# A graph network's last attention layer: residual and output bias stored early, products added by an accumulating DMA

**Profile.** One profiled execution on the slowest core, in us unless ns is written; L12 is line 12 of the kernel. 1 busy time (PEld: TensorE's weight loads), 2 busy tenths in 40 slices (PEclk: granted clock), 3 DMA queues, 4 the chain that ended last, 5 costly groups with the idle time before them and its releaser, 6 DMA issues. The chain is left out here.

```text
span 5457.6 us, 108793 instructions
## 1 busy us (share of the span) xinstructions
PE 5041.5 (92%) x24194; PEld 3588.1 (66%) x24194; DVE 4698.7 (86%) x14482; ACT 1975.4 (36%) x6836; POOL 1695.5 (31%) x1610
## 2 busy tenths in 40 slices
PE   4999799999899999989999979999999889999999
PEld 3777577777677777756666645555555557666666
DVE  7998699999899999968888867777777679999998
ACT  2565355555455555521111122222222222222222
POOL 0001444444254444445555400000000044344432
PEclk9999799999999999989999989999999989999999
DMA  4666455555445555457777745555555477777775
GB/s 133 208 220 202 128 158 157 158 157 158 134 145 158 157 157 158 154 166 241 241 241 241 226 152 182 172 181 174 178 177 176 157 245 250 247 247 251 251 249 181
DMA packets 927321, 1032.64 MB, mean 189 GB/s; under 512 B 77432, under 2 KB 844320, under 8 KB 927144
## 3 DMA queue, kind: packets, MB, share of 16 engines
q1 hardware_dynamic: 838376, 897.74, 50.7%
q0 software_dynamic: 88768, 133.02, 8.2%
HBM read 743.14 MB, written 418.35 MB: 213 GB/s over the span
## 5 line engine op out<-in xcount | busy, mean ns | idle before, releaser
L1085 POOL DMA_INDIRECT kept_rows<-table,gat_place x784 | 812.7, 1037 | 935.7 <-DVE gat_mean L1167 633.8
L1887 PE MATMUL qkv_product<-w_qkv,qkv_hidden_t 128*128 128x256 f32 (+1 forms) x3136 | 1081.1, 488 | 0.0
L1956 POOL DMA_INDIRECT kept_rows<-kv_table,dot_place x392 | 426.0, 1087 | 1846.7 <-DVE dot_place L2028 1255.0
L1282 PE MATMUL gat_p_next<-kept_w_gat,gat_mean_t 128*128 128x280 f32 x3136 | 881.6, 404 | 0.0
L1887 PEld LDWEIGHTS qkv_product<-w_qkv,qkv_hidden_t 128*128 128x128 f32 x3136 | 565.9, 190 | 232.0 <-issue 188.4
L1282 PEld LDWEIGHTS gat_p_next<-kept_w_gat,gat_mean_t 128*128 128x128 f32 x3136 | 577.8, 190 | 151.1 <-DVE gat_mean_t L1174 41.1
L1778 DVE TENSOR_TENSOR qkv_rows<-qkv_product,b_qkv_row 128x256 f32<-128x256 f32 (+1 forms) x784 | 399.9, 552 | 274.8 <-PE qkv_product L1887 272.0
L1421 POOL DMA_INDIRECT kept_rows<-table,gat_place x392 | 427.2, 1090 | 379.2 <-DVE gat_x_rows L1507 175.0
L1264 PE MATMUL gat_p_sum<-kept_rows,gat_onehot 128*128 128x264 f32 x1568 | 504.7, 404 | 20.0 <-DVE kept_rows L1151 3.1
L1347 ACT COPY gat_out_rows<-gat_p_next 128x264 f32<-128x264 f32 x784 | 296.5, 378 | 606.0 <-PE gat_p_next L1282 606.0
L1338 ACT ACTIVATE gat_mean_t<-gat_p_mean,kept_b_col 128x128 f32<-128x128 f32 x1568 | 494.3, 371 | 52.0 <-PE gat_p_mean L1273 45.5
(11 more groups left out here) (258 smaller groups left out, 9537.6 us busy)
## 6 DMA issues: line engine op xcount, KB each, us to landing
kept_rows<-table SPq DMA_DIRECT2D x168, 896.0 KB, 5.3
table<-gat_out_rows SPq DMA_DIRECT2D x112, 924.0 KB, 4.3
kv_table<-qkv_rows SPq DMA_DIRECT2D x56, 1792.0 KB, 9.4
table<-order_rows_out SPq DMA_DIRECT2D x56, 924.0 KB, 4.3
q_table<-qkv_rows SPq DMA_DIRECT2D x56, 924.0 KB, 4.3
dot_q_rows<-q_table SPq DMA_DIRECT2D x56, 924.0 KB, 9.0
x<-gat_x_rows SPq DMA_DIRECT2D x56, 896.0 KB, 5.0
dot_own_v<-kv_table SPq DMA_DIRECT2D x56, 896.0 KB, 9.8
```

The lines of the kernel that those rows point to most:

```text
L1085: pool.indirect_dma_start(rows[:, a.s, b, 0, :], None, table_in, bass.IndirectOffsetOnAxis(place[:, a.s, b:b + 1], 0), bounds_check=N - 1, ...
L1282: last = nc.tensor.matmul(p_next[q][:, 0:WCOLS], mean_t[:, ring(a, b), c, :], k.w_gat[:, layer + 1, c, :], start=(c == 0), stop=(c == 1))
L1887: last = nc.tensor.matmul(product[m][out][:, 0:cols], hidden_t[:, r, c, :], w[:, c, :], start=(c == 0), stop=(c == 1))
L1956: pool.indirect_dma_start(rows[:, a.s, b, 0:KV], None, kv_table, bass.IndirectOffsetOnAxis(place[:, a.s, b:b + 1], 0), bounds_check=N - 1, ...
```

**Old kernel.**

- median of 3 runs: 5464.52 us (5459.02 to 5469.26)
- profiled execution, its own time: 5459.3 us
- its span in the trace: 5457.6 us
- TensorE matmul (PE) busy: 5041.5 us (92%)
- VectorE (DVE) busy: 4698.7 us (86%)
- ScalarE (ACT) busy: 1975.4 us (36%)
- GpSimd (POOL) busy: 1695.5 us (31%)
- moved by DMA: 1032.64 MB, mean 189 GB/s

**Task.**

```python
h = jnp.maximum(_layernorm(x, axis=-1), 0.0)          # x: the first block's result, "x2" in the kernel
q = (h @ Wq.T + bq).reshape(N, HEAD_DIM, HEADS) * scaling
k = (h @ Wk.T + bk).reshape(N, HEAD_DIM, HEADS)
v = (h @ Wv.T + bv).reshape(N, HEAD_DIM, HEADS)
s = jnp.einsum('edh,edh->eh', q[row], k[col])
...                                                   # softmax of s over the edges of a row: attn
out = jax.ops.segment_sum(attn[:, None, :] * v[col], row, num_segments=N)
x = x + (out.reshape(N, -1) @ Wo.T + bo)              # the output
```

**Modification.**

`project` gets a second output. When a batch of x2 has been loaded for the normalisation, GpSimd adds the output bias to it and SyncE stores the sum to the output tensor. A slot of loaded rows is now also held until GpSimd has read it. In `dot_layer` x2 is no longer loaded, TensorE no longer adds the bias by a third matmul, and `finish` moves from VectorE to ScalarE as a copy of `p_next` into a buffer four batches deep; GpSimd then issues a DMA that adds this buffer to the output in HBM. Its gathers of batch a+4 are issued ahead of the accumulation of batch a. Some buffers move to memory that is free at the time (`q_rows`, `x_rows`), and some semaphores become shared ones.

```diff
@@ project
             def load(a, last=False):
                 sp.wait_ge(hid, a.i * BATCH)
+                sp.sem_inc(passed, 1)
+                sp.wait_ge(added, a.i + 1)
                 load_nodes(sp, x, xin[:, a.s], a.i, loaded[a.s], last and not padded)
+            def store_more(a, last=False):
+                sp.wait_ge(added, a.i + (RP + 1))
+                m = TAIL_FULL
...
+                    v = x_more[bass.ds(a.i * (BATCH * P), BATCH * P), :].rearrange("(b p) f -> p b f", p=P)
+                    sp.dma_start(v[:, 0:m, :], x_rows[:, a.q, 0:m, :]).then_inc(more_stored[a.q], 16)
+                    sp.dma_start(v[:, m:BATCH, :], x_rows[:, a.q, m:BATCH, :]).then_inc(more_stored[a.q], 16)
...
+        @block.gpsimd
+        def _(pool):
+            def add_more(a):
+                pool.wait_ge(loaded[a.s], (a.round + 1) * 32)
+                pool.wait_ge(more_stored[a.q], a.pairs * 32)
+                pool.tensor_tensor(x_rows[:, a.q], xin[:, a.s], more.unsqueeze(1).to_broadcast([P, BATCH, F]),
+                                   ALU.add).then_inc(added, 1)
...
@@ dot_layer, GpSimd
+            def store(a, last=False):
+                pool.wait_ge(row_done, (a.i + 1) * BATCH)
+                pool.sem_inc(passed, 1)
...
+                    v = x_out[bass.ds(a.i * (BATCH * P), BATCH * P), :].rearrange("(b p) f -> p b f", p=P)
+                    pool.dma_start(v[:, 0:m, :], out_rows[:, a.s, 0:m, :], accum_op=ALU.add).then_inc(stored[a.s], 16)
+                    pool.dma_start(v[:, m:BATCH, :], out_rows[:, a.s, m:BATCH, :], accum_op=ALU.add).then_inc(stored[a.s], 16)
...
+            def batch(a, after):
+                if after >= RG:
+                    gather(a.plus(RG))
+                store(a, after == 0)
@@ dot_layer, SyncE: load_x and the plain store go
@@ dot_layer, VectorE
-            def finish(a, b):
-                n, q = a.n(b)
-                dve.wait_ge(product, n + TURNS)
-                if b == 0:
-                    dve.wait_ge(x_loaded[a.q], (a.pairs + 1) * 16)
-                v = x_rows[:, a.q, b, :]
-                dve.tensor_tensor(v, p_next[:, 0:F], v, ALU.add).then_inc(row_done, 1)
@@ dot_layer, TensorE
                 for c in range(2):
-                    nc.tensor.matmul(p_next[:, 0:F], mean_t[:, ring(a, b), c, :], k.w_o[:, c, :], start=(c == 0), stop=False)
-                nc.tensor.matmul(p_next[:, 0:F], k.ones_b[0:3, :], k.bias_parts[:],
-                                 start=False, stop=True).then_inc(product, 1)
+                    last = nc.tensor.matmul(p_next[:, 0:F], mean_t[:, ring(a, b), c, :], k.w_o[:, c, :],
+                                            start=(c == 0), stop=(c == 1))
+                last.then_inc(product, 1)
@@ dot_layer, ScalarE
+            def finish(a, b):
+                n, _ = a.n(b)
+                act.wait_ge(product, n + TURNS)
+                if b == 0:
+                    act.wait_ge(stored[a.s], a.round * 32)
+                nc.scalar.copy(out_rows[:, a.s, b, :], p_next[:, 0:F]).then_inc(row_done, 1)
```

More of the change, by code:

```diff
@@ L101, in _ @@
             dve.wait_ge(cast, 1)
+RING_OUT = 4
 class Constants:
@@ L108, in __init__ @@
         self.pool_count = [0] * 4
+        self.out_dma = [s.sem(f"out_dma{i}") for i in range(RING_OUT)]
         self.crowded = s.sb("crowded", [P, 1], I32)
@@ L244, in sort_and_project @@
         ready_there, there, ready_back, back = (s.sem(n) for n in ("ready_there", "there", "ready_back", "back"))
[L245 to L249, removed]
+        compared, rows_found, asked, passed = (s.sem(n) for n in ("compared", "rows_found", "asked", "passed"))
+        sorted_, dealt, dealt_turned, dealt_taken, flagged, flags_summed, walled = (s.sem(n) for n in (
+            "sorted", "dealt", "dealt_turned", "dealt_taken", "flagged", "flags_summed", "walled"))
+        fetched, listed, stored = k.pool_dma[0:3]
+        fetched_before, listed_before, stored_before = k.pool_count[0:3]
         block = ctx.enter_context(nc.Block())
@@ L315, in _ @@
                 pool.dma_start(graph.edges[2 * P:2 * P + 2, :], none[0:2, 0:P]).then_inc(listed, 16)
-            pool.wait_ge(listed, 64)
+            pool.wait_ge(listed, listed_before + 64)
             pool.wait_ge(asked, 1)
@@ L326, in _ @@
                                                 bounds_check=2 * P + 1, oob_is_err=False).then_inc(fetched, 16)
-            k.pool_count[0] += 16 * NG * BC * 2
+            for i, n in enumerate((16 * NG * BC * 2, 64, 64)):
+                k.pool_count[i] += n
             pool.wait_ge(walled, 1)
@@ L332, in _ @@
                 pool.dma_start(graph.walls[3 * P:NBK, :], both[0:NBK - 3 * P, g, 3, 0:WALL]).then_inc(stored, 16)
-            pool.wait_ge(stored, 64)
+            pool.wait_ge(stored, stored_before + 64)
         @block.vector
@@ L817, in _, with load_qkv @@
             dve.sem_inc(split, 1)
-def load_qkv(nc, k, w_qkv, b_qkv):
+def load_qkv(nc, k, w_qkv, b_qkv, b_o):
     with ExitStack() as ctx:
@@ L830, in _ @@
             sp.dma_start(k.b_qkv_row[:], b_qkv.rearrange("(o n) -> o n", o=1).to_broadcast([P, 3 * F])).then_inc(loaded, 16)
-            sp.wait_ge(loaded, 32)
+            sp.dma_start(k.b_o_row[:], b_o.rearrange("(o n) -> o n", o=1).to_broadcast([P, F])).then_inc(loaded, 16)
+            sp.wait_ge(loaded, 48)
 def load_nodes(sp, x, to, i, loaded, last):
@@ L1660, in _, with project @@
             over_batches(act, first, batch)
-def project(nc, k, tag, x, parts, er=None):
+def project(nc, k, tag, x, parts, more, x_more, er=None):
     padded = x.shape[0] == NP
@@ L1684, in project @@
         own = s.sb("own", [P, F])
+        x_rows = k.rows[:, 0:2 * BATCH * F].rearrange("p (q b f) -> p q b f", q=2, b=BATCH)
+        added = s.sem("added")
+        more_stored = [s.sem(f"more_stored{i}") for i in range(2)]
         (own_product, own_summed, passed, chain, chain_scale, variances, roots, scaled, hid, hid_turned, copied, multiplied, taken) = (
@@ L1719, in store @@
                                  rows[m][:, a.q]).then_inc(stored[a.q], 16)
+            def store_more(a, last=False):
+                sp.wait_ge(added, a.i + (RP + 1))
+                m = TAIL_FULL
+                if last:
+                    n0 = (NBATCH - 1) * BATCH * P
+                    sp.dma_start(x_more[n0:n0 + m * P, :].rearrange("(b p) f -> p b f", p=P),
+                                 x_rows[:, a.q, 0:m, :]).then_inc(more_stored[a.q], 16)
+                    sp.dma_start(x_more[n0 + m * P:N, :], x_rows[0:TAIL_REST, a.q, m, :]).then_inc(more_stored[a.q], 16)
+                else:
+                    v = x_more[bass.ds(a.i * (BATCH * P), BATCH * P), :].rearrange("(b p) f -> p b f", p=P)
+                    sp.dma_start(v[:, 0:m, :], x_rows[:, a.q, 0:m, :]).then_inc(more_stored[a.q], 16)
+                    sp.dma_start(v[:, m:BATCH, :], x_rows[:, a.q, m:BATCH, :]).then_inc(more_stored[a.q], 16)
             for h in range(RP):
@@ L1725, in _ @@
                     load(batch_of(turn, h + RP))
+                    store_more(batch_of(turn, h))
                     store(batch_of(turn, h))
@@ L1730, in _ @@
                     load(a.plus(RP), h == RP - 1)
+                store_more(a, h == 2 * RP - 1)
                 store(a)
             for q in range(2):
+                sp.wait_ge(more_stored[q], 32 * (NBATCH // 2))
                 sp.wait_ge(stored[q], 16 * (NBATCH // 2) * len(parts))
+        @block.gpsimd
[5 more added lines that the diff above has]
+                                   ALU.add).then_inc(added, 1)
+            pool.sem_inc(added, RP)
+            with pool.Fori(0, turns) as turn:
+                for h in range(RP):
+                    add_more(batch_of(turn, h))
         def copy(eng, a, b):
@@ L1908, with dot_layer @@
 QROW = F + HEADS
-def dot_layer(nc, k, graph, q_table, kv_table, x_in, x_out):
+def dot_layer(nc, k, graph, q_table, kv_table, x_out):
     KV = 2 * F
@@ L1919, in dot_layer @@
         own_v = s.sb("own_v", [P, RG, BATCH, F])
-        q_rows = s.sb("q_rows", [P, 2, BATCH, QROW])
-        x_rows = s.sb("x_rows", [P, 2, BATCH, F])
+        q_rows = k.er[:, 0:2 * BATCH * QROW].rearrange("p (q b f) -> p q b f", q=2, b=BATCH)
+        out_rows = s.sb("out_rows", [P, RING_OUT, BATCH, F])
         place = s.sb("place", [P, RG, BATCH], I32)
@@ L1938, in dot_layer @@
         q_loaded = [s.sem(f"q_loaded{i}") for i in range(2)]
-        x_loaded = [s.sem(f"x_loaded{i}") for i in range(2)]
-        stored = [s.sem(f"stored{i}") for i in range(2)]
+        stored = k.out_dma
         block = ctx.enter_context(nc.Block())
@@ L1958, in gather, with first @@
                                             bounds_check=N - 1, oob_is_err=False).then_inc(gathered[a.s], 16)
-            with pool.Fori(0, turns) as turn:
-                for h in range(RG):
-                    gather(Batch(turn, h))
+            def store(a, last=False):
+                pool.wait_ge(row_done, (a.i + 1) * BATCH)
```

(37 more changed lines are left out.)

**Effect.** Slower: a run takes 1.2% more time than it did.

The changed kernel takes 5530.69 us (median of 4 runs, 5526.42 to 5535.74), against 5464.14 us of the kernel before in the same comparison: a ratio of 1.0122, 95% interval 1.0105 to 1.014. It is 66 us slower, where 104 us faster was forecast.

The account below looks back on a forecast made before the run. TensorE was taken to bound the projection and set the attention stage's new pace; 5464.5 - 130 + 20 (15 for the projection, 5 for tail and bias load) gave about 5355 us. Predicted 5360 us, range 5300 to 5440.

Parts of the forecast that it names:

- charged 15 us: Projection: cost set for 56 GpSimd adds, which may hold VectorE up a few us each, beside 51 MB more stored.
- its idle quarter mostly swallows: Projection: VectorE, idle a quarter of the time, mostly absorbs holds of a few us from each of 56 GpSimd adds.
- new pace of 16.2 us: Attention stage: TensorE, losing about 2.0 us per batch, sets the pace near 16.2 us instead of about 18.6.
- forecast 130 us: Attention stage: 56 batches at the new TensorE pace give back some 130 us.
- Two plain bytes were assumed for one accumulated byte: Attention stage DMA: at this price the engines have about 800 us of work in about 980, so it fits.
- that issuing: Attention stage: issuing the DMAs was said to cost GpSimd little; no size given.
- The rival that was named: Attention stage: accumulated byte costs six plain ones, DMA fills about 1,430 us, kernel some 5,780 us; chance of slower 0.11.

**Why the prediction was wrong.**

**The main cause: GpSimd's add holds VectorE at the wrong moment, and TensorE pays.** The prediction granted that 56 adds on GpSimd might hold VectorE up for a few us each, and charged 15 us because VectorE idles a quarter of the projection. The add costs 167 us: without it, and with all the additional stores and waits, the kernel took 5363.85 us instead of 5530.69. GpSimd adds two operands from SBUF for 4.0 us; a VectorE product of two operands in SBUF that met this add did not finish before it. That happened once in nearly every batch, and the product grew from 425 ns to as much as 4234 ns. With one operand of the product taken from PSUM it stayed at 421 ns beside the same add, and the kernel took 5367.8 us.

The Trainium skill, "SBUF — State Buffer", section "SBUF: two separate sides", states this: GpSimd and VectorE share a pair of ports that is locked for a whole instruction, and a VectorE instruction with two SBUF inputs needs it against a GpSimd instruction that reads SBUF. The trace agrees: all 54 held products end 0.28 to 0.29 us after the add, and the products with one operand in PSUM are not held.

Two operands in SBUF are not the whole condition, though: in that same kernel an instruction with a single SBUF operand, 128x7 and otherwise 172 ns, took 0.88 to 1.17 us in three batches and ended 0.03 us after an add each time.

**The step that failed is "its idle quarter mostly swallows".** A mean of idle time says nothing of when it can be used. VectorE's idle time came in small pieces, waiting for TensorE (272.0 us in 338 waits in the kernel before, 0.8 us each). The hold fell on the last three of a batch's seven blocks, since the add started when the store of an earlier batch landed; and at the end of a batch ScalarE waits for VectorE's variance, and TensorE for ScalarE. So most of the 2.4 us of a hold passed on to TensorE, the engine that bounds the stage: its gap grew from 1.01 to 2.57 us. With the same add moved to the beginning of the batch, VectorE was held for longer (175 us in all against 131 us) and the projection took 1176 us instead of 1333, 8 us more than before the change. That kernel took 5376.17 us, 12 us more than without an add: the 15 us charged would have been about right for it. They were charged without a look at the place.

**The price has a second half, TensorE's clock.** In the kernel before TensorE stood still 1.3 us at the end of a batch and was granted its full clock afterwards; now it stood still 2.4 us and was granted 0.53 of it for the next 3.6 us. Over the stretch that is 0.93 instead of 1.00, by estimate 1.7 us of the 2.9 us that a batch lost. The prediction did not have this term.

**The length of one hold, not the work, sets it.** Cut into seven instructions of 764 ns, the add is 28% more work for GpSimd and the kernel took 5381.27 us, 149 us less than with one instruction.

**The attention stage: the size came out, the reasoning did not.** The prediction took VectorE's add (2.8 us) and TensorE's bias matmul (2.0 us) off a batch of 18.6 us, let TensorE set a new pace of 16.2 us, and forecast 130 us. With a plain store in place of the accumulation the stage took 902.5 us, 135 us less than the 1037.2 of before. But 2.0 us off 18.6 leaves 16.6 us and gives 112 us; the 16.2 us follows from no row. Nor was it TensorE that set the pace. The loop makes four batches a turn and then jumps back; here is one batch behind such a jump, in the kernel before and then with the plain store (us, then the busy time of TensorE's matmuls, its weight loads, VectorE, ScalarE and GpSimd, the clock and the DMA):

```profile
4568.03:4585.82 17.79, 16.10 (x78) 11.41 (x79) 17.79 (x57) 3.85 (x14) 7.69 (x7) 1.00 0.68 226
```

```profile
4710.44:4725.87 15.43, 14.76 (x74) 11.78 (x75) 15.43 (x50) 5.70 (x20) 8.15 (x8) 1.00 0.62 198
```

VectorE works without a break in both, while TensorE stands still for 1.7 and 0.7 us and the batch is no longer than the ones behind it (17.8 and 15.4 us), in which both read as busy throughout. So, as far as these rows show, VectorE sets the pace, and the batch became 2.4 us shorter with the seven adds that VectorE lost (50 instructions instead of 57). That 130 us came so close was partly luck.

**The accumulation was mis-sized.** Two plain bytes were assumed for one accumulated byte, and that the sum would fit without a cost. GpSimd's queue in the attention stage (packets, MB, share of 16 engines), the changed kernel from 4510 to 5532 us and the one with a plain store from 4540 to 5480 us:

```profile
q0 software_dynamic: 83152, 102.53, 50.5%
```

```profile
q0 software_dynamic: 45483, 102.21, 31.8%
```

These are 516 us and 299 us of 16 engines; the gathers alone took 146 us in the kernel before (13.1% of 1117 us). So 51 MB accumulated take 370 us, 7.2 us per MB, and 51 MB stored plainly 153 us, 3.0 us per MB: a factor of 2.4. (The accumulated bytes went in some 51,800 packets, the plain ones in some 14,000; but the hardware queue of the kernel before, with about 1 KB a packet, also took 3.0 us per MB.) The DMA engines are then busy 0.88 of the time instead of 0.70, and the kernel takes 45 us more (5530.69 against 5485.43 us). They show at the jump at the end of each turn of four batches, where VectorE, waiting for nothing that the profile names, stood still 5.2 us instead of 3.0 and TensorE's clock dropped behind it. The trace's record of DMA packets points to what VectorE waits for there: each of the 12 waits holds one packet of the instruction queue, it starts 2.9 to 3.2 us into the wait with the accumulation and 0.8 to 1.3 us with the plain stores, and in both kernels VectorE goes on 2.0 to 2.2 us behind its start. So it is the instructions of the next turn, as far as the trace tells, that come later. What in the accumulation delays them stays open: its packets, or GpSimd's issuing of the two DMAs of a batch, which lasts 2.9 us (4714.52 to 4717.43 us) instead of 1.7 us with the plain stores (4707.54 to 4709.25 us). (The prediction had put that issuing down as costing little.)

**The sum.** In the two profiled executions the attention stage became 93 us shorter (135 us won, 41 us of them given back to the accumulation) and the projection 165 us longer, where 130 us shorter and 15 us longer had been forecast.

**The rival that was named did not come.** The prediction's way to a slower kernel was an accumulation six times as dear as a store; it was 2.4 times, and the loss came from the other stage.

**What to carry to other kernels.**

Before an elementwise instruction is given to an idle GpSimd, look for the VectorE instructions beside it, those that read two operands from SBUF above all, and at what waits for them: a hold can be as long as GpSimd's instruction, so cut it into short pieces, place it where VectorE has time to recover, or let VectorE read one operand from PSUM. Idle time of a supporting engine is slack only at the places where nobody waits for it; read it from the timeline at the seams of a batch, not from the share of the stage. Count the bytes of an accumulating DMA at their own price (here 2.4 times that of stored ones): the DMA engines had room for them on average (0.88 busy), and the accumulation still took back nearly a third of what the stage had won.

**What the runs showed of the hardware.**

- GpSimd's add of 128x1792 f32 took 3.99 us in the mean, and of 128x256, 764 ns. The Trainium skill, "GPSIMD Engine Reference", section "3.1 Elementwise — side-by-side cycle accounting", gives 4497 ns for 2048 columns, from which 3.9 us is an estimate for 1792; the trace agrees.
- A hold does not go by the length of VectorE's own instruction: one of 128x7 that needs 167 ns took 3.3 us in the mean when it came just after the start of an add.
- A VectorE instruction with one SBUF operand (128x7, 172 ns) took up to 1174 ns beside GpSimd's add and ended 0.03 us after it.
- An accumulating DMA of 1 KB rows kept the DMA engines busy 2.4 times as long as a plain store of the same bytes from the same queue (370 against 153 us for 51 MB), and in the batches shown GpSimd's issuing lasted 2.9 us instead of 1.7 us.
- At a loop's jump VectorE went on 2.0 to 2.2 us after a packet of the instruction queue had started, in all 12 waits of each kernel looked at.
- In the two batches shown, a gap of TensorE of 1.3 us left its clock at the upper level, and after one of 2.4 us the granted clock was 0.53 over 3.6 us.
